# Query and key halves go from tile to tile into the score operands, without a scratch tensor in DRAM

**Trace summary.** One profiled execution on the slowest core, in us unless ns is written; L12 is line 12 of the kernel. 1 busy time (PEld: TensorE's weight loads), 2 busy tenths in 40 slices (PEclk: granted clock), 3 DMA queues, 4 the chain that ended last, 5 costly groups with the idle time before them and its releaser, 6 DMA issues.

```text
span 362.7 us, 3988 instructions
## 1 busy us (share of the span) xinstructions
PE 323.1 (89%) x1392; PEld 154.2 (43%) x1395; DVE 229.5 (63%) x320; ACT 228.2 (63%) x352; POOL 24.1 (7%) x23
## 2 busy tenths in 40 slices
PE   7788978885999999999999888883999999997886
PEld 2584523342545455545543333242434444443232
DVE  2493322397997886887894220256799999993201
ACT  4334778522056677678688648277989898882280
POOL 9030113000000000000000000300000000000300
PEclk9978899996599999999999999998799999998999
DMA  7965000016622021022000000006761120000001
GB/s 277 409 239 196 0 1 1 2 43 188 231 60 61 2 59 61 3 60 60 2 4 1 0 0 2 0 13 190 249 186 59 41 66 12 2 0 5 3 2 58
DMA packets 11658, 25.82 MB, mean 71 GB/s; under 512 B 1968, under 2 KB 2096, under 8 KB 11120
## 3 DMA queue, kind: packets, MB, share of 16 engines
q1 hardware_dynamic: 11632, 25.50, 21.1%
HBM read 18.55 MB, written 8.91 MB: 76 GB/s over the span
## 4 chain that ended last, share of the span: by engine, by line
PE 51%; DVE 30%; ACT 10%; issue 4%; DMA 3%; SPq 1%; DVEq 0%; ACTq 0%
DVE prob L837 19%; PE ps L469 10%; PE ps L486 9%; PE ps L443 6%; PE ps L393 5%; PE ps L385 5%; PE ps L369 3%; PE ps L364 3%; DVE mx L771 3%; DMA state<-xT 2%; ACT lnv L999 2%; PE ps L557 2%; ACT rstd L1001 1%; ACT prob L1107 1%; PE ps L454 1%
## 5 line engine op out<-in xcount | busy, mean ns | idle before, releaser
L469 PE MATMUL ps<-qg,kg 128*128 128x512 f32 x256 | 95.6, 441 | 6.5 <-DVE vx L732 5.6
L771 DVE TENSOR_REDUCE mx<-ps 128x1 f32<-128x512 f32 x128 | 79.9, 683 | 16.9 <-PE ps L443 16.8
L1107 ACT ACTIVATE prob<-ps 128x512 f32<-128x512 f32 x128 | 67.3, 598 | 24.6 <-PE ps L469 24.2
L469 PEld LDWEIGHTS ps<-qg,kg 128*128 128x128 f32 x256 | 46.1, 194 | 67.4 <-ACT prob L1107 27.3
L837 DVE TENSOR_TENSOR prob<-prob,bias_k 128x2048 f32<-128x2048 f32 x32 | 70.8, 2278 | 3.6 <-ACT prob L1092 3.6
L486 PE MATMUL ps<-prob,vx 128*32 128x512 f32 x512 | 68.0, 604 | 2.4 <-DVE prob L837 1.0
L1092 ACT ACTIVATE prob<-ps 128x1024 f32<-128x1024 f32 x64 | 62.2, 1031 | 7.8 <-PE ps L469 5.2
L443 PE MATMUL ps<-kg,qg 128*128 128x512 f32 x128 | 55.9, 467 | 6.2 <-DMA kg<-split_k 5.8
L1177 POOL TENSOR_SCALAR state_b<-state,gate_b 128x512 f32<-128x512 f32 x10 | 15.6, 1566 | 317.4 <-DVE state L694 302.7
L443 PEld LDWEIGHTS ps<-kg,qg 128*128 128x128 f32 x128 | 26.4, 209 | 19.0 <-DVE mx L771 8.1
L385 PE MATMUL ps<-xm,weights 128*128 128x512 f32 x44 | 20.9, 608 | 7.6 <-DVE xm L682 5.1
(11 more groups left out here) (152 smaller groups left out, 294.8 us busy)
## 6 DMA issues: line engine op xcount, KB each, us to landing
qg<-split_q SPq DMA_DIRECT2D x16, 256.0 KB, 2.7
kg<-split_k SPq DMA_DIRECT2D x64, 64.0 KB, 2.4
weights<-weights_in SPq DMA_DIRECT2D x1, 2052.0 KB, 15.1
weights<-weights_in SPq DMA_DIRECT2D x1, 1536.0 KB, 9.9
bias_k<-bias_by_key SPq DMA_DIRECT2D x1, 1024.0 KB, 18.7
weights<-bias_by_query SPq DMA_DIRECT2D x1, 1024.0 KB, 4.9
split_q<-rows_q SPq DMA_DIRECT2D x2, 512.0 KB, 7.7
split_k<-rows_k SPq DMA_DIRECT2D x2, 512.0 KB, 8.5
```

Of the source, the lines that this page charges most:

```text
L469: mm(ps[:, e % ring, :], kg[i % RING][:, j, kt * P:(kt + 1) * P], qg[i % RING][:], start=True, stop=True).then_inc(s["b_raw"], 1)
L771: V.tensor_reduce(dst, bank, AX.X, ALU.max).then_inc(s["a_max"], 1)
L1107: A(prob_of(e), ps[:, e % ring, :], ACT.Exp).then_inc(s["b_exp"], 1)
```

**Timings so far.**

| | before |
|---|---|
| median of 3 runs | 363.78 us (362.99 to 364.79) |
| the profiled execution's own time | 364.67 us |
| its span, first to last instruction | 362.7 us |
| TensorE matmul busy | 323.1 us (89%) |
| VectorE busy | 229.5 us (63%) |
| ScalarE busy | 228.2 us (63%) |
| GpSimd busy | 24.1 us (7%) |
| mean granted TensorE clock | 0.948 |
| DMA traffic | 25.82 MB |

**Task.**

```python
# third layer
q = q * cos + rotate_half(q) * sin
k = k * cos + rotate_half(k) * sin
attn = softmax(jnp.einsum('bhnd,bhmd->bhnm', q, k) * scale)
out = jnp.einsum('bhnm,bhmd->bhnd', attn, v)
x = x + gate_msa * (out.transpose(0, 2, 1, 3).reshape(B, N, C) @ Wo)
...
# fourth layer
q = q * rsqrt(sum(q * q, -1)) * sm
k = k * rsqrt(sum(k * k, -1))
attn = softmax(jnp.einsum('bhqd,bhkd->bhqk', q, k) + attn_bias)
out = jnp.einsum('bhqk,bhkd->bhqd', attn, v)
x = x + (out.transpose(0, 2, 1, 3).reshape(b, l, c) @ proj_w.T + proj_b) * g1
```

**Patch.** The scratch tensors, their constant rows and the copies into them are gone. Each group is filled by copies from the tiles of the halves: three of 32 rows into qg, one per role, and twelve of 8 rows into kg, three per head. Where a ring slot is used again in the first attention, two copies first set the shift rows of qg to zero from a tile of zeros. Of the first group of the first attention, SyncE issues nine copies and ScalarE six. The rows of ones are put into kg once, from mrow, and the normalised outputs go into xc and sq instead of hid, because hid is read until the last group is filled.

```diff
-        onorm = hid[:, :, :, :].rearrange("p a b t -> p (a b) t")
-        warm = sb("warm", [P, T], mybir.dt.bfloat16)
+        warm = sb("warm", [P, T], F32R)
-        scratch = {(a, t): nc.dram_tensor(f"split_{t}{a}", [NG * HG * DH, ROLES, T], F32).ap()
-                   for a in range(2) for t in "qk"}
...
+        def onorm(r):
+            return (xc, sq)[r // RB][:, r % RB, :]
+
+        def staged(v, i):
+            return 16 * sum(9 if v == 0 and g == 0 else 17 if v != BOUNDED and g >= RING else 15 for g in range(i % RING, i + 1, RING))
+
+        def send_key(eng, dst, i, j, part, done):
+            b, rows = i // GB, slice((i % GB) * SP + j * DH, (i % GB) * SP + (j + 1) * DH)
+            src = (qh, ql)[part][1][rows, b, :]
+            for role in ((0, 2), (1,))[part]:
+                eng.dma_start(dst[SP * j + role:SP * (j + 1):ROLES, j, :].bitcast(F32), src.bitcast(F32)).then_inc(done, 16)
...
+            def clear_shift(u, done):
+                for t in range(2):
+                    sp.dma_start(qg[u][SHIFT_ROLE + ROLES * t::SP, :].bitcast(F32), warm[0:HG, :].bitcast(F32)).then_inc(done, 16)
...
                     def stage(i):
                         if i >= RING:
                             sp.wait_ge(s["b_raw"], 16 * (i - RING + 1))
-                        if i in (0, 1, GB):
-                            sp.wait_ge(att[a][f"split_w{(0, 1, GB).index(i)}"], 16 * 4)
                         done = s[f"stage{i % RING}"]
-                        sp.dma_start(qg[i % RING][:].bitcast(F32),
-                                     scratch[a, "q"][i * SP:(i + 1) * SP].rearrange("d r n -> (d r) n")).then_inc(done, 16)
-                        for j in range(HG):
-                            rows = slice(SP * j, SP * (j + 1))
-                            head = slice((i * HG + j) * DH, (i * HG + j + 1) * DH)
-                            sp.dma_start(kg[i % RING][rows, j, :].bitcast(F32),
-                                         scratch[a, "k"][head].rearrange("d r n -> (d r) n")).then_inc(done, 16)
+                        if v != BOUNDED and i >= RING:
+                            clear_shift(i % RING, done)
+                        b, rows = i // GB, slice((i % GB) * SP, (i % GB + 1) * SP)
+                        heads = range(2) if v == 0 and i == 0 else range(HG)
+                        sp.wait_ge(att[a]["hi"], 2 * b + 1)
+                        for role in (0, 1):
+                            sp.dma_start(qg[i % RING][role::ROLES, :].bitcast(F32), qh[0][rows, b, :].bitcast(F32)).then_inc(done, 16)
+                        sp.wait_ge(att[a]["lo"], 2 * b + 1)
+                        sp.dma_start(qg[i % RING][2::ROLES, :].bitcast(F32), ql[0][rows, b, :].bitcast(F32)).then_inc(done, 16)
+                        sp.wait_ge(att[a]["hi"], 2 * b + 2)
+                        for j in heads:
+                            send_key(sp, kg[i % RING], i, j, 0, done)
+                        sp.wait_ge(att[a]["lo"], 2 * b + 2)
+                        for j in heads:
+                            send_key(sp, kg[i % RING], i, j, 1, done)
...
                     stage(0)
-                    send(1)
                     stage(1)
-                    send(2)
                     if v != BOUNDED:
                         stage_m(0)
...
                         A(qh[t][:, b, :], xn[:, b, :] if t == 0 else junk[b][:], ACT.Copy).then_inc(s["hi"], 1)
+                        if n == 1:
+                            act.wait_ge(s_rows, 16 * RING * HG)
+                            for part in range(2):
+                                act.wait_ge(s[("hi", "lo")[part]], 2)
+                                for j in range(2, HG):
+                                    send_key(act, kg[0], 0, j, part, s_stage_act)
                         if t == 1:
                             act.wait_ge(s["v_mm"], b + 1)
```

More of the change, by code:

```diff
@@ L86, with build @@
 MLPS_BLOCKS = {m[2]: m[1] for m in MLPS}
-def build(nc, xT, loads, bias_q, bias_k, rows_q, rows_k, out):
+def build(nc, xT, loads, bias_q, bias_k, out):
     ctx = ExitStack()
@@ L163, in build @@
         qmul = sb("qmul", [P, 3])
-        warm = sb("warm", [P, T], mybir.dt.bfloat16)
+        warm = sb("warm", [P, T], F32R)
+        warm_b = warm[:].bitcast(mybir.dt.bfloat16)
         flag = sb("flag", [1, 1], mybir.dt.int32)
@@ L193, in build @@
                              "l0_q_features", "l0_y", "l0_y_ready", "l0_silu", "l0_out"))
-        s_rows = sem("rows_written")
+        s_rows, s_rows0, s_stage_act = sem("shift_rows_of_keys"), sem("shift_rows_of_queries"), sem("first_keys_from_act")
         s_warm = sem("warm_zeros")
@@ L206, in build @@
                 att[a] |= {n: sem(f"{n}{a}") for n in (
-                    "qkv", "rot", "qsum", "hi", "lo", "split_w0", "split_w1", "split_w2", "v_mm", "v_ready", "proj", "t1", "t2", "qf",
+                    "qkv", "rot", "qsum", "hi", "lo", "v_mm", "v_ready", "proj", "t1", "t2", "qf",
                     "nrm", "q_scale", "ln")}
@@ L276, in _ @@
             sp.dma_start(bq_sb, bias_q).then_inc(ld_bq, 16)
-            for a in range(2):
[L279 to L296, removed]
+            sp.wait_ge(s_warm, 1)
+            sp.wait_ge(s_ones, 2 * RING + 1)
+            for u in range(RING):
+                for j in range(HG):
+                    sp.dma_start(kg[u][SP * j + SHIFT_ROLE:SP * j + 2 * ROLES:ROLES, j, :].bitcast(F32), mrow[0][0:2, :].bitcast(F32)).then_inc(s_rows, 16)
+            def clear_shift(u, done):
+                for t in range(2):
+                    sp.dma_start(qg[u][SHIFT_ROLE + ROLES * t::SP, :].bitcast(F32), warm[0:HG, :].bitcast(F32)).then_inc(done, 16)
+            for a in range(2):
                 def groups(v):
@@ L332, in groups @@
                             stage_m(i + 1)
-                send(0)
-                sp.wait_ge(s_rows, 64)
                 if a == 0:
-                    sp.wait_ge(s_ones, RING)
+                    sp.wait_ge(s_rows, 16 * RING * HG)
                     groups(0)
                 else:
+                    sp.wait_ge(att[0]["b_raw"], NE)
+                    for u in range(RING):
+                        clear_shift(u, s_rows0)
+                    sp.wait_ge(s_rows0, 16 * 2 * RING)
                     by_bound(sp, groups)
@@ L353, in keep_warm @@
                 for _ in range(count):
-                    mm(ps[:, bank, :], warm[:, 0:P], warm[:], start=True, stop=True)
+                    mm(ps[:, bank, :], warm_b[:, 0:P], warm_b[:, 0:T], start=True, stop=True)
             def center(n, b):
@@ L439, in a_block @@
                         if n % 16 == 0:
-                            pe.wait_ge(s[f"stage{i % RING}"], (1 + HG) * 16 * (i // RING + 1))
+                            pe.wait_ge(s[f"stage{i % RING}"], staged(v, i))
+                            if v == 0 and i == 0:
+                                pe.wait_ge(s_stage_act, 16 * 6)
                         if n >= BANKS:
@@ L556, in project @@
                         pe.wait_ge(s["o_norm"], b * RB + g + 1)
-                        return mm(ps[:, b, :], w(("l2_o", "l3_o")[a], g * P), onorm[:, b * RB + g, :],
+                        return mm(ps[:, b, :], w(("l2_o", "l3_o")[a], g * P), onorm(b * RB + g),
                                   start=(g == 0), stop=(g == RB - 1))
@@ L669, in _ @@
             V = nc.vector
-            V.memset(warm[:], 0.0).then_inc(s_warm, 1)
+            V.memset(warm[:].bitcast(F32), 0.0).then_inc(s_warm, 1)
             def norm(n, b):
@@ L802, in normalise @@
                             by = rstd[:, r % 2, :]
-                        V.tensor_tensor(onorm[:, r, :], osb[r % 2][:], by, ALU.mult).then_inc(s["o_norm"], 1)
+                        V.tensor_tensor(onorm(r), osb[r % 2][:], by, ALU.mult).then_inc(s["o_norm"], 1)
                     def add_bias(e):
@@ L1020, in attention @@
                         A(qh[t][:, b, :], xn[:, b, :] if t == 0 else junk[b][:], ACT.Copy).then_inc(s["hi"], 1)
+                        if n == 1:
[4 more added lines that the diff above has]
+                                    send_key(act, kg[0], 0, j, part, s_stage_act)
                         if t == 1:
                             act.wait_ge(s["v_mm"], b + 1)
-                            act.wait_ge(s_ones, RING + 5)
+                            act.wait_ge(s_ones, 2 * RING + 6)
                             for g in range(GB):
@@ L1165, in _ @@
                 G.memset(kg[u][:].bitcast(F32), 0.0).then_inc(s_ones, 1)
+            for u in range(RING):
+                G.memset(qg[u][:].bitcast(F32), 0.0).then_inc(s_ones, 1)
+            G.memset(mrow[0][:].bitcast(F32), 1.0).then_inc(s_ones, 1)
             for u in range(2):
@@ L1276 @@
     arrays["bias_by_key"] = np.ascontiguousarray(bias.T.reshape(TT, P, T).transpose(1, 0, 2))
-    arrays["rows_q"] = np.zeros((NG * HG * DH, T), f)
-    arrays["rows_k"] = np.tile((np.arange(DH) < 2).astype(f)[None, :, None], (NG * HG, 1, T)).reshape(-1, T)
```

(3 more changed lines are left out.)

**Effect.** Slower: a run takes 20.1% more time than it did.

The changed kernel takes 436.85 us (median of 4 runs, 435.81 to 437.95) against 363.58 us: 1.201 times as long, 95% interval 1.197 to 1.205. The profiled execution has a span of 436.2 us and a mean granted clock of 0.886, where the kernel before has 362.7 us and 0.948.

What follows compares the result with a forecast made beforehand. TensorE was taken to bound the first attention, waiting on SyncE's issues, and VectorE the second: 363.8 + 30 + 3 - 1.5 + 0.5 = 395.8 us, stated as 395, with 8 chances in 10 between 384 and 406.

Steps and rivals of the forecast that it cites:

- What bounds the first attention: First attention from about 102 us: TensorE sets the pace; the 4.2 us from slot release to first product have no slack.
- What an issue costs: SyncE, first attention: 0.46 to 0.53 us per issue, 7.8 to 9.0 us for seventeen; TensorE stands about 6 us per group.
- The clock behind the stalls: First attention: only TensorE's standing counted, 30 us over five groups plus 3 us for the third; no lower-clock term.
- The second attention: VectorE sets the pace at 8.8 us per group; 15 issues of some 7 us fit, first group costs perhaps 0.5 us.
- The start: Start of first attention: the 2.21 us reload goes, ScalarE issues six copies ahead of its value copies; 1.5 us gained.

**Why the prediction was wrong: what one copy costs its issuer.**

The main cause of the slowdown is the number of copies that SyncE has to issue for each group of heads, 17 or 15 where it was five. The same key copies in half the number, with the same bytes, took 396.4 us instead of 436.9; all copies unchanged, but six of each group issued by GpSimd, took 402.3 (one run each); the same number with half the bytes stayed at 436.5.

- **What bounds the first attention: right.** The prediction said that a group's copies may be issued only when a slot of the ring of three comes free, that the time from that release to the first product on them (4.2 us) had no slack, and that more issues would stop TensorE in every later group. In the kernel before, the weight load of that product already waits 0.23 us for the copies. In the changed kernel TensorE stops at that product, the first maxima block of a group, in the six groups from the third on.
- **What an issue costs: the step that failed.** The prediction took 0.46 to 0.53 us per issue, from copies out of DRAM and small copies out of the maxima tile, so 17 issues were to take 7.8 to 9.0 us. (The four copies out of DRAM that it names took 2.09 us, 0.52 each; 0.46 fits the 1.82 us of most other groups.) The 17 issues took 11.4 us in the fourth group and 10.95 in the groups behind it. An 8-row copy from tile to tile takes 0.62 us on SyncE and follows the one before after 0.67 (8.04 us for twelve), and a 32-row copy takes 0.57 to 0.59. From release to first product it became 12.8 us in the fourth group instead of the forecast 10.2, and the stall 8.4 us instead of 6. All six stalls come to 46.4 us, where the prediction had 33 (five times 6 and once 3).
- **The clock behind the stalls: a term left out.** The prediction counted the standing time alone. The granted clock over the groups of the first attention fell from 1.00 to 0.79. After TensorE had stood in the fourth group from 127.8 us on, the clock was 0.50 from 132 to 141 us, the lower of its two levels (1.2 instead of 2.4 GHz), and so TensorE ran for about 5 us behind the stall: eight value products took 1.94 us there and 1.07 us later. TensorE's busy time for the same products grew from 71.39 to 87.47 us, by 16.1 us. With 36 products on zeros put into each stall the clock stayed at 1.00 and the kernel took 424.3 us, 12.5 us less, although the filled pauses were 2.9 us longer than the stalls; so this term is some 15 to 16 us. The Trainium skill, page "TensorE: Matmul & The Clock Gate", section "HAM oscillation — how this bites in real kernels", describes the pattern: waits for data that recur let the clock fall back before each new piece of work. This trace agrees, with 0.79 and six recurrences.
- **The second attention: wrong by the same mis-sized cost.** The prediction said that 15 issues of about 7 us fit within VectorE's 8.8 us per group, with a lead of two groups and 0.5 us lost at the start. They took 9.95 us against VectorE's 8.9, so the lead never arose: SyncE issued all eight groups from 306.47 to 387.21 us without a pause. The first score came 2.55 us later than before, counted from the end of the first attention, and VectorE then waited for 7.1 us in all between its products, where before it had waited only ahead of the first. The stretch from the end of the first attention to the end of the second grew by 10.7 us. With six key copies per group instead of twelve that stretch was 124.85 us, as before the change (124.84).
- **The start: wrong.** The prediction gave 1.5 us back for the dropped trip through DRAM. The first maxima block starts at 86.16 us instead of 86.04, because ScalarE spends 4.89 us on issuing six copies ahead of the value copies that this block waits for. With the first group's key copies halved, three on ScalarE and three on SyncE, the block started at 84.56 us, which is the gain that the prediction expected.

The terms add up to 46.4 + 16.1 + 10.7 = 73.2 of the 73.3 us that the change costs. Of the 41 us by which the prediction's sum of 395.8 us was short, the mis-sized issue makes about 13 in the first attention and 10 in the second, the clock 16, and the start 1.6.

The Trainium skill, page "Perfetto Trace Analysis", section "What "DMA-bound" means", lists the sequencer as a bound of its own, to be recognised by an issuer's track that is solid with DMA slices. This trace agrees: SyncE issues for 11.4 us without a gap while the DMA engines are busy for 9% of the stretch from 102 to 236 us. The same section of the Trainium skill says that large descriptors are what matter there. The runs here differ: halving each row from 2 KB to 1 KB moved the time by 0.3 us, within the spread of the runs, and what counted was the number of copies.

Why a copy from tile to tile costs SyncE more than one out of DRAM, and one of 8 rows (0.67 us) more than one of 16 (3.75 us for six, 0.62 each) or of 32, was not tried.

**What to carry to other kernels.**

Dropping a round trip through memory can cost more than it saves when the memory did the rearranging: what was one strided load becomes many copies, and the engine that issues them pays for each. Count the issues per turn of the ring, times the cost of the nearest like copy in the trace, and hold that against the time from the release of a slot to its first use and against the slowest engine's time per turn. Where the sum says that TensorE will stand, add the stretch at the lower clock that follows; and where copies can't be merged, an idle engine can issue part of them. That softened the loss here and did not undo it: with six copies of each group on GpSimd the kernel took 402.3 us, where it was 363.6 before the change.

**What the runs showed of the hardware.**

An issue's time did not depend on bytes: 12 key copies took 8.48 us in the same place with 16 KB and with 8 KB each. Nor did it grow with rows: tile-to-tile copies of 8, 16 and 32 rows took SyncE about 0.67, 0.62 and 0.57 us each. GpSimd issued six 8-row copies in 3.07 us, 0.51 each, less than SyncE (4.05 us for six); ScalarE took 4.89 us for six.

A gap of about 8 us on TensorE was followed by about 5 us at the lower clock, and filler products in the gap kept the clock at full level. The filler had a price of its own: in the third group the stall of 6.3 us became a pause of 7.6 us. Shorter gaps cost most of that clock too: with six stalls of 2.0 to 3.7 us, in the kernel with half the key copies, TensorE was busy for 129.9 us from the first maxima block to the end of the first attention, against 132.9 us with stalls of 6.3 to 8.4 us and 116.0 us before the change.
